# Attention heads of neighbouring blocks taken in turn, and maxima laid out evenly over time

### What does this kernel compute?

```python
# _L0_gnn_ref(A, X, W, b): S = 25
scores = jnp.where(A != 0, -jnp.arange(N), -jnp.inf)
vals, idx = jax.lax.top_k(scores, S)               # the first 25 neighbours
feats = jax.vmap(lambda x, i: x[i])(X, idx)        # gather
agg = jnp.where(valid[..., None], feats, -inf).max(axis=2)
agg = jnp.where((degree <= S)[..., None], jnp.maximum(agg, 0.0), agg)
out = jax.nn.relu(jnp.einsum('bnf,fo->bno', concat([X, agg], -1), W) + b)

# _L0_ffn_ref: 4 heads n, 4 experts e, d = 32
sx = einsum('bsh,ndh->bnsd', x, hl_w) + hl_b
q = einsum('bnsd,neod->bneso', sx, wq); k = einsum(sx, wk); v = einsum(sx, wv)
scores = einsum('bnesd,bntd->bnest', q, k) * d ** 0.5 + causal
att = softmax(scores, -1)
qkv = where(sx == 0, 0, einsum('bnest,bntd->bnesd', att, v))
gs = softmax(einsum('bnsf,nef->bnse', out, gate_w) + gate_b, -1)
mixed = sum over e of out * gs;  resid = sx[n, n]
hn = layernorm(mixed + resid)                      # then a two-layer ffn per head,
...                                                # layer norm, a gate over heads
# result
x = x + _L0_gnn_ref(adj, _layernorm(x), ...)
x = x + _L0_ffn_ref(_layernorm(x), ...)
```

### What does the change do?

Jobs no longer run block by block. After the 4 heads of block 0, the heads of each second-half block are taken in turn with heads of first-half blocks: heads 0 and 1 of the second-half block of batch b are each followed by head 2 or 3 of the first-half block of the same batch, and heads 2 and 3 by head 0 or 1 of the first-half block of batch b+1. For the last batch the order is thus (15,0), (14,2), (15,1), (14,3), (15,2), (15,3), as (block, head). The units of the maxima are no longer placed within their own job: they are laid out backwards from the end with a spacing of 1.6 times their modelled need, no earlier than the job's loads. The query load, the load of the mask rows (rep) and the row of maxima get new modelled times, and a score column is modelled at 0.00335 us instead of 0.00316 us.

Buffers: the DRAM copy of q is a ring of four, that of sx is kept for each block, and the head outputs o_t have 8 places instead of 6. The tiles xn2 and xn2_t now share memory with xnr and agg_t, with the waits that follow. The reciprocal of the denominators is a stage of its own (rden), ahead of the gate.

```diff
@@ -31,10 +31,21 @@
     SPLIT = [[(0, 4), (4, 8)] for b in range(B)]
     BLOCKS = [(b, lo, hi) for b in range(B) for lo, hi in SPLIT[b]]
     NB = len(BLOCKS)
-    JOBS = [(f, n) for f in range(NB) for n in range(NH)]
+
+
+    LAG = 2
+    JOBS = [(0, n) for n in range(NH)]
+    for b in range(B):
+        for n in range(NH):
+            JOBS.append((2 * b + 1, n))
+            if n < LAG and b > 0:
+                JOBS.append((2 * b, NH - LAG + n))
+            elif n >= LAG and b + 1 < B:
+                JOBS.append((2 * b + 2, n - LAG))
     NJ = len(JOBS)
-    first_block = {b: min(f for f in range(NB) if BLOCKS[f][0] == b) for b in range(B)}
-    last_block = {b: max(f for f in range(NB) if BLOCKS[f][0] == b) for b in range(B)}
+    JOB = {block_head: j for j, block_head in enumerate(JOBS)}
+    first_block = {b: 2 * b for b in range(B)}
+    last_block = {b: 2 * b + 1 for b in range(B)}
     width = lambda f: P * (BLOCKS[f][2] - BLOCKS[f][1])
 
 
...
@@ -78,7 +89,7 @@
 
     GATHER, GATHER0 = 31.3, 25.0
     gathered = lambda g: GATHER0 + GATHER * (g + 1)
-    COL_US = 0.00316
+    COL_US = 0.00335
     RANK = 2 * ROUNDS + 2
     AGG = 5
     rank_time = [max(8 + 10.6 * g, gathered(g - IDX + 1) + 8) for g in range(TILES)]
...
@@ -96,7 +107,9 @@
                         (7, "pre_norm"), (10, "pre_store")):
             at(t0 + d, name, b)
 
-    start, end, ready = {}, {}, {}
+    start, end, ready, loaded, maxima = {}, {}, {}, {}, {}
+    SPREAD = 1.6
+    ROW = 7.5
     for f, (b, lo, hi) in enumerate(BLOCKS):
         a = gathered(T * b + hi - 1) + 10.5
         for d, name in ((-12, "row_load"), (-6, "xn_t"), (-5.6, "xn_c"), (0.3, "agg_t"), (0.8, "agg_c"), (2, "gnn"),
@@ -105,24 +118,23 @@
                         (13, "sx_lo"), (13.5, "sx_store"), (13, "v"), (13.5, "v_c")):
             at(a + d, name, f)
         ready[f] = a + 14
-        for n in range(NH):
-            j = NH * f + n
-            q = max(ready[f] + 2 * n, start.get(j - 2, 0) + 2)
-            for d, name in ((0, "q"), (0.5, "q_hi"), (2, "q_lo"), (3, "q_store"), (6, "qk_load")):
+    q, load = 0, 0
+    for j, (f, n) in enumerate(JOBS):
+        if True:
+            q = max(ready[f], start.get(j - 2, 0) - 6, q + 2)
+            for d, name in ((0, "q"), (0.5, "q_hi"), (2, "q_lo"), (3, "q_store")):
                 at(q + d, name, j)
+            load = max(q + 6, end.get(j - 3, 0) + 0.3, load)
+            at(load, "qk_load", j)
             units = MAXU[max_from[j]:max_from[j + 1]]
-            begin = max(q + 10, start.get(j - 1, 0) + 1)
             need = sum(k * cols * 0.00125 + 0.3 for _, _, _, k, cols, _ in units)
-            start[j] = max(end.get(j - 1, 0), begin + need + 6.5)
-            room = start[j] - 6.5 - max(begin, start[j] - 6.5 - 2.5 * need)
-            for u in range(len(units)):
-                t = start[j] - 6.5 - room * (len(units) - u) / len(units)
-                at(t, "max", max_from[j] + u)
-                at(t + 1.6, "total", max_from[j] + u)
-            at(start[j] - 5.7, "row_t", j)
-            at(start[j] - 5.1, "row_c", j)
-            at(start[j] - 4.5, "row_in", j)
-            at(start[j] + 1, "rep_load", j)
+            loaded[j] = load + 7
+            maxima[j] = max(maxima.get(j - 1, 0), loaded[j]) + 1.15 * need
+            start[j] = max(end.get(j - 1, 0), maxima[j] + ROW)
+            at(start[j] - ROW + 0.8, "row_t", j)
+            at(start[j] - ROW + 1.4, "row_c", j)
+            at(start[j] - ROW + 2.0, "row_in", j)
+            at(max(start.get(j - 1, 0) + 4, ready[f] + 4), "rep_load", j)
             t = start[j]
             for g in range(group_from[j], group_from[j + 1]):
                 for u in range(unit_from[g], unit_from[g + 1]):
@@ -131,7 +143,9 @@
                 at(t + 1.7, "pv", g)
             end[j] = t
             at(t + 3, "out_o", j)
-        t = end[NH * f + NH - 1]
+    for f in range(NB):
+        t = end[JOB[f, NH - 1]]
+        at(start[JOB[f, NH - 1]] - ROW + 2.5, "rden", f)
         for d, name in ((6, "lgt"), (6.6, "lgt_c"), (8.4, "lg_r"), (9.2, "gate1"), (12, "gate_ex"), (13, "gate2"),
                         (15, "gr_t"), (15.5, "gr_c"), (16.8, "gr_lo"), (26.5, "mix"), (27, "mix_c"),
                         (28, "mix_store")):
@@ -139,6 +153,20 @@
         for n in range(NH):
             at(t + 18.2 + 1.8 * n, "gt", NH * f + n)
             at(t + 19.6 + 1.8 * n, "og", NH * f + n)
+
+    latest, t = {}, end[NJ - 1]
+    for u in reversed(range(len(MAXU))):
+        j, _, _, k, n_cols, _ = MAXU[u]
+        t = min(t, start[j] - ROW) - SPREAD * (k * n_cols * 0.00125 + 0.3)
+        latest[u] = t
+    begins, t = [], 0
+    for u, (j, *_) in enumerate(MAXU):
+        t = max(t + 0.3, latest[u], loaded[j])
+        begins.append(t)
+    for u, t in enumerate(begins):
+        at(t, "max", u)
+
+        at(min([t + 1.6] + [x - 0.01 for x in begins[u + 2:u + 3]]), "total", u)
...
@@ -181,8 +209,8 @@
     table_v = [table[b][0:N, :].rearrange("(t p) c -> p t c", p=P) for b in range(B)]
     x2_d = rows(nc.dram_tensor("x2_rows", (B, N, C), F32, kind="Internal").ap())
     mix_d = nc.dram_tensor("mixed_cols", (NB, P, 512), F32, kind="Internal").ap()
-    sx_d = nc.dram_tensor("sx_cols", (2, 3, P, 512), F32, kind="Internal").ap()
-    q_d = nc.dram_tensor("q_cols", (2, 2, P, 512), F32, kind="Internal").ap()
+    sx_d = nc.dram_tensor("sx_cols", (NB, 3, P, 512), F32, kind="Internal").ap()
+    q_d = nc.dram_tensor("q_cols", (4, 2, P, 512), F32, kind="Internal").ap()
...
@@ -234,8 +262,7 @@
-        xn2 = sb("xn2", [P, 4, C])
-        xn2_t = sb("xn2_t", [P, 512])
+        xn2, xn2_t = xnr, agg_t
...
-        OS = 6
-        o_t = [sb(f"o_t{i}", [P, 512]) for i in range(OS)]
+
+        o_t = [sb(f"o_t{i}", [P, 512]) for i in range(2 * NH)]
+        head = lambda f, n: o_t[NH * (f % 2) + n]
         JT = 4 * NH
...
-                    wait(sp, xnt_pe, k)
+                    wait(sp, xn2t_pe, k)
...
-
-                    if k >= 2:
-                        j = NH * (k - 2) + NH - 1
-                        sp.wait_ge(qk_in[j % 3], 96 * (j // 3 + 1))
-                        sp.wait_ge(rep_in[j % 2], 64 * (j // 2 + 1))
                     sp.wait_ge(sx_dve, k + 1)
-                    sp.dma_start(sx_d[k % 2, 0, :, 0:w], sx[k % 2][:, 0:w]).then_inc(sx_stored[k % 2], 16)
-                    sp.dma_start(sx_d[k % 2, 1:3, :, 0:w].rearrange("h p c -> p h c"),
+                    sp.dma_start(sx_d[k, 0, :, 0:w], sx[k % 2][:, 0:w]).then_inc(sx_stored[k % 2], 16)
+                    sp.dma_start(sx_d[k, 1:3, :, 0:w].rearrange("h p c -> p h c"),
                                  sx_hl[:, :, 0:w].bitcast(F32)).then_inc(sx_stored[k % 2], 16)
...
-                    if k >= 2:
-                        sp.wait_ge(qk_in[(k - 2) % 3], 96 * ((k - 2) // 3 + 1))
-                    sp.dma_start(q_d[k % 2, :, :, 0:w].rearrange("h p c -> p h c"),
+                    if k >= 4:
+                        sp.wait_ge(qk_in[(k - 4) % 3], 96 * ((k - 4) // 3 + 1))
...
-                    wait(act, gnn_pe, k)
+                    wait(act, sx_pe, k)
...
-                    wait(act, xn2t_pe, k)
...
-                    wait(act, sx_pe, k)
...
-                        act.wait_ge(gate_dve, gate_at(f - 2, "rd"))
+                        act.wait_ge(rden_dve, f - 1)
...
-                    if k >= OS:
-                        dve.wait_ge(mix_pe, JOBS[k - OS][0] + 1)
-                    dve.scalar_tensor_tensor(o_t[k % OS][:, 0:w], rep[k % 2][:, 0:w], 0.0, PVO[:, 0:w],
+                    wait(dve, mix_pe, f - 1)
+                    dve.scalar_tensor_tensor(head(f, n)[:, 0:w], rep[k % 2][:, 0:w], 0.0, PVO[:, 0:w],
                                              ALU.not_equal, ALU.mult).then_inc(ot_dve, 1)
+                elif kind == "rden":
+                    nt = width(k) // P
+                    dve.wait_ge(den_act, max_from[JOB[k, NH - 1] + 1])
+                    wait(dve, gate_dve, gate_at(k - 1, "gr") if k else 0)
+                    dve.reciprocal(rden[:, 0:NH * nt, :], den[k % 2][:, 0:nt, :, :].rearrange("p t n e -> p (t n) e"))\
+                       .then_inc(rden_dve, 1)
                 elif kind == "gate1":
...
-                    dve.wait_ge(den_act, max_from[NH * (k + 1)])
-                    dve.reciprocal(rden[:, 0:a, :], den[k % 2][:, 0:nt, :, :].rearrange("p t n e -> p (t n) e"))\
-                       .then_inc(gate_dve, 1)
                     dve.wait_ge(lg_pe, k + 1)
...
```

### What does the profiler show before the change?

How to read it: one execution, slowest core, us unless ns; L and a number is a source line. 1 busy time by engine, 2 the same in 40 slices (tenths; PEclk the granted TensorE clock), 3 DMA queues, 4 the chain that set the end, 5 groups by cost and what they waited for, 6 DMA issues and landing times.

```text
span 2830.9 us, 33847 instructions
## 1 busy us (share of the span) xinstructions
PE 2061.4 (73%) x10811; PEld 1035.6 (37%) x10811; DVE 1877.7 (66%) x2739; ACT 1685.7 (60%) x3928; POOL 1603.4 (57%) x1632
## 2 busy tenths in 40 slices
PE   0014758878787778878887787887788788888895
PEld 0002324434343434434343343433344343444342
DVE  6997768765878568865876657795765455544551
ACT  0003537665667548756675656785677566766683
POOL 6674577773577637754575435676467756660000
PEclk9995758876789669967798878997789787888896
DMA  4446565575366555664455554566546645553110
GB/s 98 89 101 138 112 127 123 116 133 125 83 137 128 109 116 115 142 114 124 86 130 124 106 124 91 106 138 123 100 110 122 117 111 96 110 103 98 41 36 16
DMA packets 203210, 305.80 MB, mean 108 GB/s; under 512 B 44597, under 2 KB 103417, under 8 KB 203033
## 3 DMA queue, kind: packets, MB, share of 16 engines
q0 software_dynamic: 51200, 104.96, 26.7%
q1 hardware_dynamic: 151832, 198.68, 24.9%
HBM read 239.48 MB, written 62.95 MB: 107 GB/s over the span
## 4 chain that ended last, share of the span: by engine, by line
PE 33%; DVE 23%; POOL 14%; issue 11%; ACT 10%; DMA 8%; SPq 2%; ACTq 0%; DVEq 0%; POOLq 0%
POOL fetched L518 14%; PE MX L797 7%; PE PVO L840 6%; DVE mx L1032 6%; PE G L824 5%; ACT MX L631 4%; DVE top L978 4%; DVE score L980 4%; DMA q_st<-mrow 2%; DVE fetched L990 2%; PE PVO L737 2%; ACT probs L620 2%; PE MX L804 2%; PE G L782 2%; DMA q_cols<-q_hl 1%
## 5 line engine op out<-in xcount | busy, mean ns | idle before, releaser
L518 POOL DMA_INDIRECT fetched<-table,index x1600 | 1590.6, 994 | 929.4 <-issue 478.1
L1032 DVE TENSOR_REDUCE mx<-MX 128x1 fp32r<-128x640 f32 (+6 forms) x704 | 718.0, 1025 | 597.4 <-PE MX L804 594.3
L620 ACT ACTIVATE probs<-G 128x512 f32<-128x512 f32 (+1 forms) x1216 | 679.3, 578 | 543.7 <-PE G L827 380.2
L631 ACT ACTIVATE MX<-MX,mx 128x128 f32<-128x128 f32 (+7 forms) x1024 | 735.1, 721 | 148.4 <-DVE mx L1032 142.5
L824 PE MATMUL G<-q_st,k_st 97*128 97x512 f32 (+3 forms) x1536 | 619.5, 455 | 133.4 <-DMA q_st<-mrow 48.6
L797 PE MATMUL MX<-k_st,q_st 96*128 96x512 f32 (+3 forms) x1536 | 560.9, 452 | 191.2 <-ACT MX L631 143.7
L797 PEld LDWEIGHTS MX<-k_st,q_st 96*128 96x128 f32 x1536 | 296.8, 229 | 307.4 <-ACT MX L631 204.6
L737 PE MATMUL PVO<-still 128*128 128x256 bf16 x1391 | 401.8, 289 | 0.0
L840 PE MATMUL PVO<-probs,v_sb 128*32 128x512 f32 (+3 forms) x3072 | 383.6, 576 | 19.3 <-ACT probs L620 19.2
L824 PEld LDWEIGHTS G<-q_st,k_st 97*128 97x128 f32 x1536 | 302.3, 216 | 240.4 <-DMA q_st<-mrow 61.0
L978 DVE MAX8 top<-score 128x8 f32<-128x1024 f32 x256 | 312.6, 1221 | 2.8
(11 more groups left out here) (152 smaller groups left out, 1656.8 us busy)
## 6 DMA issues: line engine op xcount, KB each, us to landing
q_st<-q_cols SPq DMA_DIRECT2D x192, 256.0 KB
adj_t<-in_adj SPq DMA_DIRECT2D x64, 512.0 KB
q_cols<-q_hl SPq DMA_DIRECT2D x64, 512.0 KB, 3.5
fetched<-table,index POOLq DMA_INDIRECT x1600
rep<-sx_cols SPq DMA_DIRECT2D x256, 64.0 KB
k_st<-sx_cols SPq DMA_DIRECT2D x192, 64.0 KB
sx_cols<-sx_hl SPq DMA_DIRECT2D x16, 512.0 KB, 4.6
xa<-in_x SPq DMA_DIRECT2D x8, 512.0 KB
```

Of the source, the lines that this page charges most:

```text
L518: pool.indirect_dma_start(fetched[k % 2][:, r, :], None, table[k // T][:, :], bass.IndirectOffsetOnAxis(ap=index[:, k % IDX, r:r + 1], axi ...
L620: act.activation(probs[k % NP][:, 0:ne * w], gbank("score", k)[:, 0:ne * w], ACT.Exp)\
L631: last = act.activation(MX[k % 2][:, base:base + n_cols], MX[k % 2][:, base:base + n_cols], ACT.Exp, bias=mx[j % 2][:, e, t:t + 1].bitcast ...
L1032: dve.tensor_reduce(mx[j % 2][:, e0:e0 + ne, t], src, AX.X, ALU.max, negate=True).then_inc(mx_dve, 1)
```

### What were the times without the change?

| | before |
|---|---|
| time, median of 3 runs | 2831.84 us (2823.49 to 2835.39) |
| profiled execution: time, span | 2833.02 us, 2830.9 us |
| TensorE busy | 2061.4 us (73%) |
| VectorE busy | 1877.7 us (66%) |
| ScalarE busy | 1685.7 us (60%) |
| GpSimd busy | 1603.4 us (57%) |
| granted TensorE clock, mean | 0.818 |

### What happened to the run time?

Run time went down by 3.6%.

| | before | after |
|---|---|---|
| time, median (lowest to highest) | 2833.61 us (2823.49 to 2837.28) | 2729.07 us (2726.57 to 2731.11) |
| span of the profiled execution | 2830.9 us | 2726.5 us |
| TensorE busy | 2061.4 us | 2003.3 us |
| TensorE not busy (span less busy) | 769.5 us | 723.2 us |
| granted TensorE clock, mean | 0.818 | 0.859 |

The ratio is 0.9636, with a 95% interval of 0.9609 to 0.9663: 104.5 us faster. Of the 104.4 us in the span, 58.1 are busy time of TensorE and 46.3 its idle time. The work is the same but for 47 more zero matmuls (1438 against 1391). In time, the last gather is issued 153.3 us earlier, and 48.9 us of that are lost again behind it. The split into busy and idle time is from one profiled execution of each kernel: the four of the changed kernel had mean clocks of 0.843 to 0.859, and the one at 0.843 was the fastest.

The account below looks back on a forecast made before the run. No single engine was taken to bound the kernel: the engines follow one fixed order, with TensorE nearest to full. From 2832 us, less 145 saved in steady batches, plus 29 at the end, came 2716 us, range 2610 to 2835 us.

Parts of the forecast that it names:

- evening out the load: Steady batches: heavy and light load taken evenly; TensorE busy 132 of 150 us throughout saves 19 us in each of 7.
- heads of another block beside each block start: Block starts: the next block's chain, which stood alone, gets heads of the other block beside it; no separate size given.
- no matmul is added: Whole kernel: the change was said to add no matmul.
- The idle part: Steady batches: 300 us become 281 us with TensorE busy 132 of 150 us, 19 us saved in each of 7.
- the clock's part: First half of a batch: at 0.91 its 115 us would shrink by about 19, worth some 21 us more a batch.
- Steady saving 145 us: Steady batches: 130 to 280 us to be saved, with the low end, 145 us, counted on.
- The batch of 300 us in the forecast: Steady batches: the pattern comes back each 300 us, holding 248 us of TensorE, and would shrink to 281 us.
- ScalarE's waits for scores stay: ScalarE's waits for scores, 318 us, were to stay, so the low end of the saving was counted on.
- End 29 us longer by two light heads behind a heavy one: After the last gather: two light heads now stand behind the first head of block 15, costing 29 us more.
- the gathers' wait for VectorE: Gathers waited 359 us for VectorE's aggregation, which stands behind attention in its program; no saving was priced.
- The way to the other side: Mid heavy heads: modelled positions put TensorE behind late gathers or loads, losing 19 us per half batch; 2880 us, slower 0.17.

Follow-up runs that it names:

- the two kernels with dense maxima: The changed kernel with maxima spaced at 1.0 instead of 1.6, 3056.32 us; apparently also the one with maxima packed behind the previous job's row, 3100.18 us.

### Why was the prediction right, and which terms of it were off?

The cause of the 104.5 us is the alternation of heavy (second-half) and light (first-half) heads together with maxima that are spread out. Neither works alone. With block order put back and all else as changed, the kernel took 2831.27 us (ratio 0.998). With the heads alternating but the maxima spaced at 1.0 instead of 1.6 times their modelled need, it took 3056.32 us, and the changed kernel takes 2729.07 us.

Against block order with all else as changed, the changed kernel shows less waiting of TensorE for ScalarE to free a bank of the maxima: 157.6 instead of 207.9 us.

**That the change gains by evening out the load: in line with the rows, but not shown as the cause by itself.** The forecast named two mechanisms, heads of another block beside each block start and an even load, and no run separates them. From 600 to 1200 us TensorE is busy 479.8 us both before and after. But before, 150-us stretches had clocks of 0.65 to 0.92, and after of 0.78 to 0.89, and GpSimd's gathers did 425.0 us of work in that time instead of 381.0. With block order put back and the maxima spread, though, the same stretches were busy 114 to 120 us at 0.76 to 0.84, as even as in the changed kernel, and nothing was gained (2831.27 us). So it takes more than even stretches.

**The clock.** In stretches of 3 us from 2340 to 2400 us before, the granted clock is 0.50 up to 2364 us and 1.00 from 2367 us on, its half and full level, 1.2 and 2.4 GHz. A figure between them is a mix over a longer stretch. The Trainium skill, "TensorE: Matmul & The Clock Gate", Part 1 on the clock gate, says that the slow state is the default and activity releases it. The rows of the kernel before agree: the two stretches in which TensorE was busy 114.2 and 108.3 of 150 us had clocks of 0.65 and 0.71, the two with 130.0 and 127.3 us had 0.92. In block order with the maxima spread, 119.7 us went with 0.77 and 116.4 us with 0.84, so the busy time of a stretch does not give its clock by itself.

**How the saving splits: wrong in its parts.** The forecast was 2716 us, from a saving of 145 us in the steady batches and a cost of 29 us at the end. It took 130 of the 145 us from idle time (seven batches of 18.5 us), and nearly nothing from the clock. It had also said that no matmul is added, and 47 zero matmuls were. By one profiled execution of each kernel, 58.1 us of the gain are busy time of TensorE, in spite of these, and only 46.3 us are idle time. The idle part was put far too high and the clock's part too low, and that the two make up for each other is luck. TensorE's idle time ahead of the score matmuls fell from 133.4 to 50.9 us, in it the wait for the row of maxima from 48.6 to 10.3 us. A part of that came back elsewhere: ahead of the matmuls of the maxima it rose from 191.2 to 206.7 us, and ahead of the zero matmuls from nothing to 32.1 us.

**Steady saving 145 us: near, but measured with two heads fewer.** The block inputs (x2, 16 of them) came every 158.1 us before (204.2 to 2576.2 us) and every 147.3 us after (203.3 to 2412.6 us), here before and then after:

```profile
L1006 DVE SCALAR_TENSOR_TENSOR x<-G,xr x16: 678/690/693, 204.2 to 2576.2; 128x512 f32<-128x512 f32 x16
```

```profile
L1027 DVE SCALAR_TENSOR_TENSOR x<-G,xr x16: 678/690/692, 203.3 to 2412.6; 128x512 f32<-128x512 f32 x16
```

That is 21.6 us a batch, and 163 us over the 7.5 batches. Measured at the last gather it is 153.3 us. But by then 54 of the 64 heads are done in place of 56, so a part of this saving is only put off to the end. The batch of 300 us in the forecast was the late, short kind; the mean before was 316 us. What an even load can reach was set a bit high: late in the kernel the two halves of a batch are busy 121.9 and 130.1 of 150 us, at 0.85 and 0.92, not 132 at 0.91 in both.

**That ScalarE's waits for scores stay: not so.** From 600 to 2540 us they fell from 441.4 us (318.0 + 123.4, its two groups of such waits) to 372.9 us (220.6 + 152.3).

**End 29 us longer by two light heads behind a heavy one: the wrong step.** The end behind the last gather grew by 48.9 us, and not for that reason. With these two heads moved ahead of the last block in the changed kernel, the time was 2744.91 us, no better. Those two heads stood behind the last gather before as well, since all of blocks 14 and 15 did. What is new there is two heavy heads of block 13: 54 of 64 head outputs were out by the last gather, in place of 56, and 1513 matmuls were left instead of 1223. VectorE waited only 8.5 us before and 4.8 us after for gathered rows, so it is the fixed list that sets which heads stand behind the last gather, and not how fast the gathers run. The alternation is not needed for it: in block order with the new modelled times this end took 320.1 us with the maxima spread and 368.7 us without. Which of the new times moves the heads back was not tested. The two misses, 8 to 18 us more saved and 20 us more spent, are thus in part the same two heads, counted out of the one and into the other. Together they left the forecast 13 us under the measured time: 104.5 us were gained in place of 116.

**What the gathers have to do with it.** The forecast named the gathers' wait for VectorE but gave it no price. That wait fell from 359.2 to 139.6 us. With only 12 of 25 gathers issued, the kernel before took 2752.65 us and the changed one 2684.03 us, a gap of 68.6 us. So about 36 us of the gain come with the gathers' load, and the larger part does not. By which way they come is open: VectorE hardly waited for gathered rows in either kernel (8.5 and 4.8 us), so the gathers' long wait is a sign of VectorE's list running late and not itself what held up the kernel. The Trainium skill, "TensorE: Matmul & The Clock Gate", under its note on engine queue depths, says that ScalarE and VectorE take their queue strictly in order. The trace agrees: in the kernel before, GpSimd stood idle for 17.1 us until 1380.9 us, while VectorE worked through reductions of maxima and head outputs that stand between the steps of the aggregation it waited for.

**The way to the other side: positions can cost far more than forecast, and by another wait.** The forecast named modelled positions that the chip doesn't keep, which put TensorE behind late gathers or loads, at 2880 us. With the maxima spaced at 1.0 the kernel took 3056.32 us, and the wait that grew is the one for a free bank of the maxima. Of the 348.9 us more in the span, 241.2 are busy time of TensorE, at a mean clock of 0.795 instead of 0.859, and 107.7 are idle time. The rows give an estimate of why the maxima were too dense. A unit of the maxima goes through TensorE (541.5 + 230.4 us over 704 units, 1.10 us), VectorE (719.3 / 704, 1.02 us) and ScalarE (735.5 + 216.8 over 704, 1.35 us), one after the other: 3.47 us on one bank, so at best one unit per 1.74 us on two banks. A heavy head has 16 units, hence 28 us. The model's need for them is 3328 x 4 x 0.00125 + 16 x 0.3 = 21.4 us. At a spacing of 1.0 they are placed faster than the banks can turn, and at 1.6 (34 us) slower. TensorE's wait for ScalarE to free a bank was 334.8 us against 157.6 us, and scores behind it in its program waited too, ScalarE's idle time before them going from 458.6 to 840.3 us. The chain is argued from mean durations; the waits and the time are measured. That the maxima merely came too late is not what the rows show: TensorE's idle time ahead of the score matmuls was 30.1 us, against 50.9 us.

**The other parts of the change.** With block order and the old rule for maxima, but the rings, shared tiles, separate reciprocal and new modelled times kept, the kernel took 2878.92 us (ratio 1.0156): in block order they cost about 40 us together. Spreading the maxima made block order 48 us faster again.

**What stays open.** Whether covering the start of a block gains by itself, or the even load does. With the heads swapped only at block borders the kernel took 2853.16 us (ratio 1.0095), but TensorE then waited 70 us more for the row loads (228.8 against 158.6 us), and moving the tail's store out of the DMA queue's way didn't remove that (2852.35 us, 225.2 us). Without these 70 us it might have been near 2780 us, by an estimate that takes them off whole.

### What carries over to other kernels?

Where engines follow one fixed order and no engine is full, look at the clock and the busy time of equal stretches before counting the idle time: the same busy time can hold more matmuls. When heads of different sizes are alternated, work out how fast the buffers of the feeding chain can turn (the sum of its engines' durations over the number of buffers) and space the chain by no less, rather than by the matmul time alone. Here that is an estimate, and it fits the only two spacings that were run, 1.0 and 1.6. And when a fixed list is made anew, count the units of work that stand behind the last gather in each trace; the order of the last few says little.

### What was not expected of the hardware?

The same 96x512 and smaller matmuls of the maxima took 440 ns in the mean in the changed kernel, at a mean granted clock of 0.859, and 485 and 496 ns in the two kernels with dense maxima, at 0.795 and 0.771. TensorE's busy share was no lower in the first of them (2244.5 of 3075.4 us, 73%), so a busy share by itself hid 241 us more of TensorE's busy time for the same matmuls.
